# One semaphore wait moved ahead of the first layer norm, in a four-layer kernel paced by selective scans

**Trace summary.** One profiled execution on the slowest core, in us unless ns is written; L12 is line 12 of the kernel. 1 busy time (PEld: TensorE's weight loads), 2 busy tenths in 40 slices (PEclk: granted clock), 3 DMA queues, 4 the chain that ended last, 5 costly groups with the idle time before them and its releaser, 6 DMA issues.

```text
span 3821.3 us, 64705 instructions
## 1 busy us (share of the span) xinstructions
PE 3254.7 (85%) x22078; PEld 2679.1 (70%) x22078; DVE 2825.9 (74%) x3590; ACT 2918.7 (76%) x6624; POOL 2856.1 (75%) x3087
## 2 busy tenths in 40 slices
PE   5577788889888989989888999889888999987876
PEld 2456677777777778777777778777777778775643
DVE  0467778778787878778787878789687888784721
ACT  0568788888888898888888888888888888884522
POOL 0387989878787888878787888889787888882600
PEclk9799999999999999999999999999999999998976
DMA  3122222222222222212122222222122222221100
GB/s 158 52 56 76 78 71 77 71 62 82 62 73 65 78 69 69 73 61 84 58 75 65 78 66 69 75 63 84 57 75 63 78 69 69 71 67 35 42 2 10
DMA packets 140808, 257.09 MB, mean 67 GB/s; under 512 B 15905, under 2 KB 33313, under 8 KB 140081
## 3 DMA queue, kind: packets, MB, share of 16 engines
q1 hardware_dynamic: 140482, 252.95, 21.5%
HBM read 233.16 MB, written 5.05 MB: 62 GB/s over the span
## 4 chain that ended last, share of the span: by engine, by line
PE 41%; ACT 23%; DVE 13%; issue 8%; POOL 7%; DMA 2%; SPq 0%; DVEq 0%; POOLq 0%; ACTq 0%
PE ps_b L565 8%; ACT decay L630 8%; PE ps_y L593 7%; POOL g L684 5%; DVE hst L669 5%; PE ps_v L756 5%; ACT dbut L640 4%; PE ps_x L756 3%; PE ps_x L762 3%; PE ps_x L1265 2%; POOL dbut L649 2%; PE ps_x L1290 2%; ACT pT L1344 2%; PE ps_x L765 2%; DVE xn_a L742 2%
## 5 line engine op out<-in xcount | busy, mean ns | idle before, releaser
L684 POOL TENSOR_TENSOR g<-hst,c_bc 128x512 f32<-128x512 f32 x1536 | 1989.6, 1296 | 562.2 <-PE ps_y L593 397.5
L669 DVE TENSOR_TENSOR_SCAN hst<-decay,ps_b 128x512 f32<-128x512 f32 x1536 | 1830.8, 1211 | 493.8 <-ACT decay L630 213.3
L630 ACT ACTIVATE decay<-delta,acoef 128x256 f32<-128x256 f32 x3072 | 1376.7, 498 | 7.6 <-DVE hst L669 7.3
L565 PE MATMUL ps_b<-ident,dbut 128*128 128x128 f32 x6144 | 951.7, 278 | 270.1 <-DVE hst L669 143.1
L649 POOL TENSOR_TENSOR dbut<-dut,bcm 128x256 f32<-128x256 f32 x1536 | 973.5, 634 | 206.3 <-ACT dut L855 206.3
L565 PEld LDWEIGHTS ps_b<-ident,dbut 128*128 128x128 f32 x6144 | 712.5, 143 | 352.9 <-issue 214.5
L593 PE MATMUL ps_y<-ident,g 128*128 128x128 f32 x6144 | 948.4, 278 | 6.9 <-POOL g L684 4.2
L593 PEld LDWEIGHTS ps_y<-ident,g 128*128 128x128 f32 x6144 | 747.6, 143 | 137.1 <-issue 41.3
L640 ACT ACTIVATE dbut<-dut,bcm 128x256 f32<-128x256 f32 x1536 | 766.8, 500 | 53.8 <-PE ps_b L565 50.0
L1290 PE MATMUL ps_x<-qT,kT 18*128 18x256 f32 x1024 | 158.6, 430 | 17.4 <-ACT pT L1344 16.6
L1344 ACT ACTIVATE pT<-ps_x 128x1024 f32<-128x1024 f32 x128 | 129.3, 1010 | 53.7 <-PE ps_x L1300 48.3
(11 more groups left out here) (192 smaller groups left out, 4076.6 us busy)
## 6 DMA issues: line engine op xcount, KB each, us to landing
c_bc<-c_rows SPq DMA_DIRECT2D x768, 256.0 KB, 3.2
rows_bc<-mod_rows SPq DMA_DIRECT2D x16, 384.0 KB, 4.3
weights<-in_weights_dram SPq DMA_DIRECT2D x1, 5792.0 KB
ada_w<-in_ada_w_dram SPq DMA_DIRECT2D x1, 5120.0 KB
x<-in_x_dram SPq DMA_DIRECT2D x16, 256.0 KB, 3.8
x0p<-x SPq DMA_DIRECT2D x16, 256.0 KB, 2.3
xr<-x SPq DMA_DIRECT2D x16, 256.0 KB, 3.7
x<-x SPq DMA_DIRECT2D x16, 256.0 KB, 2.6
```

Of the source, the lines that this page charges most:

```text
L565: last = nc.tensor.matmul(ps_b[:, u % 2, e * T + t * P:e * T + (t + 1) * P], dbut[:, u % NDBU, t, e * P:(e + 1) * P], ident[:, :], is_tran ...
L630: last = nc.scalar.activation(decay[:, u % (DA_AHEAD + 2), e, :], delta[s][:, eb, :], ACT.Exp, scale=acoef[:, s, eb, n:n + 1])
L669: nc.vector.tensor_tensor_scan(line(hst[:, u % NHST, :, :].rearrange("p e t -> p (e t)")), line(decay[:, u % (DA_AHEAD + 2), :, :].rearran ...
L684: nc.gpsimd.tensor_tensor(g[:, u % NG, :, :], hst[:, u % NHST, :, :], c_bc[:, k % NCB * CHUNK + n % CHUNK, :].unsqueeze(1) .broadcast_to([ ...
```

**Old kernel.**

- median of 3 runs: 3829.97 us (3823.02 to 3835.18)
- profiled execution, its own time: 3823.02 us
- profiled execution, span: 3821.3 us
- PE busy: 3254.7 us (85%)
- DVE busy: 2825.9 us (74%)
- ACT busy: 2918.7 us (76%)
- POOL busy: 2856.1 us (75%)
- mean granted TensorE clock: 0.951 of full speed

**Reference program.**

```python
def _L0_cond_ref(x, c, ...):              # x (16, 256, 256), c (16, 512)
    ada = silu(c) @ Wada.T + bada
    shift, scale, gate = jnp.split(ada, 3, axis=1)
    x_ssm = _ln(x, norm1_g, norm1_b)                               # first norm: needs x only
    x_ssm = x_ssm * (1.0 + scale[:, None, :]) + shift[:, None, :]  # needs the modulation rows
    skip = x_ssm
    x_ssm = _ln(x_ssm, norm2_g, norm2_b)
    mz = einsum('bsd,ed->bse', x_ssm, Wz) + bz
    mx = einsum('bsd,ed->bse', x_ssm, Wx) + bx
    z1 = _ssm(mz @ Wc1.T + bc1, ...)                # h = dA_t * h + dBu_t; y = einsum('ben,bn->be', h, C_t)
    z2 = flip(_ssm(flip(mz @ Wc2.T + bc2), ...))
    out = (silu(mx) * (z1 + z2)) @ Wf.T + bf + skip
    return x + gate[:, None, :] * out

x = _L0_cond_ref(...); x = _L1_cond_ref(...)        # layer 1: a third _ssm, 512 channels, 16 states
x = _L2_cond_ref(...); x = _L3_cond_ref(...)
```

**Modification.** The wait for the modulation rows goes in front of the statistics, and the layout loops are shorter.

VectorE's wait for the `rows_bc` load stands at tick -2, behind the wait for `x0` and ahead of the statistics, instead of at tick 8 ahead of the modulation. `TICKS` is 2 x `DRAIN` = 224 past the last base where it was 448. The last place of the last stage lies 211 past that base (`l3`, SP), so every generator still comes to its end, and no engine instruction comes from the ticks that are cut.

```diff
         def l0_in_vector(dve, ch, b, at):
             yield next(at)
             dve.wait_ge(S["x_in"], nth("x_in", b, 16))
+            dve.wait_ge(S["row_in"], nth("row_in", b, 16))
...
             norm_stats(ch, b, "a1", x0)
             yield next(at)
-            dve.wait_ge(S["row_in"], nth("row_in", b, 16))
             ch.done(norm_scale(dve, b, "a1", modulate))
             norm_stats(ch, b, "a2", xa)
...
         BASE[LAST + 1] = BASE[LAST] + DRAIN
         BASE[LAST + 2] = BASE[LAST + 1] + DRAIN
-        TICKS = BASE[LAST + 2] + 4 * DRAIN
+        TICKS = BASE[LAST + 2] + 2 * DRAIN
```

**Estimate beforehand.** The prediction took VectorE's stop for the x0 load to be on the path. About 15 us of longer stops less about 3 us made good gave 3830 + 12 = 3842 us, range 3831 to 3850 us.

**Effect.** New time over old: 1.0077, so slower.

| | before | after |
|---|---|---|
| median, 10 runs each | 3820.9 us (3808.76 to 3841.75) | 3852.53 us (3836.92 to 3867.51) |
| ratio | 1 | 1.0077, interval 1.0050 to 1.0103 |
| profiled execution, span | 3821.3 us | 3850.0 us |
| mean granted TensorE clock | 0.951 | 0.947 |

The changed kernel is 0.77% slower, 31.6 us by the medians: about twice the 15 us that the stop was to grow by. Both programs execute the same instructions, 64705 of them. The busy time hardly moves (DVE 2825.9 to 2824.3 us, ACT 2918.7 to 2918.2 us, POOL 2856.1 to 2854.6 us), but for PE, which does the same 22078 matmuls in 3267.6 us instead of 3254.7.

A forecast was written before the change was run, and what follows sets the result against it.

The forecast's parts named there:

- VectorE already waits at the x0 load, on the path: At the statistics of x0: VectorE waits for the x0 load in 15 of 16 elements, 49.6 us in all, on the path.
- All of the rows load's delay lengthens the stop, 0.94 us each, 14.1 us in all: At the x0 statistics: the rows load ends about 0.94 us after x0, lengthening 15 stops by 14.1 us, about 15 with the first.
- The wait taken away at tick 8 and the shorter loops give nothing back: At tick 8 no wait stood, as the rows had landed; shorter layout loops drop no instruction; both change nothing.
- The sum, 15 us of longer stop less 3 us made good: Whole kernel: 15 us of longer stops, about 3 us made good as buffers refill where another engine paces, 12 us net.

**Why the prediction had the way right and the size too small.**

**The main cause.** The change makes VectorE wait for the modulation rows as well as for x0 in 15 of 16 batch elements, 68.4 us instead of 49.6. That costs in two ways. The stop is longer, and TensorE, which waits for the scans, stands idle 3.4 to 5.3 us at a stretch instead of 2.2 to 4.0; behind such a gap its granted clock drops from 2.4 to 1.2 GHz, after 12 of 13 stops against 7 of 13 before. The clock makes about 16 to 23 of the 31.6 us (0.77%), half or more, and the length the rest. With 20 zero transposes put into the gap, and the stop itself still 65.0 us, the kernel took 3827.95 us instead of 3852.53; that gives back 24.6 us. The same filling, with 16 transposes, gave the kernel before a little too (3812.31 us, 0.1% by the ratio and 8.4 us by the medians), as it also had some falls. What is left between the two filled kernels is what the longer stop costs without most of its falls: 15.6 us by the medians, 0.17% or 6.5 us by the ratios; taken from 31.6 us and from 0.77%, that leaves 16 and 23 us for the clock. Each ratio is known to about 0.2%, so neither split is sharp. The clocks of the single runs say much the same. Over 11 runs the changed kernel has a mean clock of 0.9468, over 34 runs the kernel before has 0.9519, which is 410 and 368 us at 1.2 GHz. Among those 34 runs, each microsecond more at 1.2 GHz went with 0.45 us more time, so the 42 us come to an estimated 19 us.

**"VectorE already waits at the x0 load, on the path" was right.** The stop is in the chain of waits in both traces. With both loads issued four ticks earlier, so that it was gone, both kernels ran 29 us faster than before (0.9923 and 0.9925), and the moved wait then made no difference.

**"All of the rows load's delay lengthens the stop, 0.94 us each, 14.1 us in all" was right in kind and somewhat small.** It measured 18.8 us, 1.25 us each. The rows took 4.5 us to land in the new trace by the median, and no longer 4.3; four of the stops were 5.4 to 6.0 us long.

**"The wait taken away at tick 8 and the shorter loops give nothing back" was right.** With the loads early, before and after differ by 1.5 us (3793.98 and 3795.49), inside their intervals.

**The sum, 15 us of longer stop less 3 us made good, failed: it left out the clock, and that put the measured time outside the range.** The 12 us it gives for the length lie within what the length measured, 6.5 to 15.6 us. What failed is that the length was the whole sum: the clock behind the longer stop was put at nothing, and it measured 16 to 23 us. The page of the kernel before showed a mean clock of 0.951, and its long rounds (218 us beside 211 us) were in the trace. What one fall behind the stop costs is seen in single rounds: 214.98 us with a stop of 4.32 us and that one fall, 211.55 us in the filled kernel with a stop of 4.18 us and none, 3.4 us apart. (Rounds of 218 us have three falls more, further on.) How much of the length is made good stays open. Rounds in which the clock never left 1.00 took 209.80 us with no stop, 210.91 with one of 2.78 us, and 211.55 with one of 4.18 us, so that the last 1.4 us of stop cost 0.6. But over twelve rounds the two filled kernels, with the same 68 us at 1.2 GHz, lie 14.4 us apart for 11.5 us more of stops.

**The base hid part of the miss, by luck.** The forecast was added to 3830 us, the median of three runs; ten runs gave 3820.9. The time missed the forecast of 3842 us by 10.5 us, but the change itself was put at 12 us and cost 31.6. A sum of 12 us on the measured base is 3833 us.

The mean clock says how much time TensorE spends at 1.2 GHz: 2 x (1 - 0.951) x 3821.3 = 374 us before, 2 x (1 - 0.947) x 3850.0 = 408 us after, 2 x (1 - 0.953) x 3828.0 = 360 us with the gap filled.

**VectorE's hold is enough, without the transfer.** The kernel before with its first statistics taken twice, about 0.9 us per element and no wait moved, took 3857.88 us (1.0085), with falls behind 11 of 13 stops.

The Trainium skill, in "TensorE: Matmul & The Clock Gate", section "HAM oscillation — how this bites in real kernels", describes the same course: a wait for a DMA leaves TensorE idle, its clock drops, and the next stretch of work begins slow. This case's traces agree: 18 matmuls in 3.5 us at 0.51 behind a gap of 3.57 us, 31 at 1.00 behind a gap of 2.16 us.

**What stays open.** The clock also falls at some places 70 to 115 us behind the stop's load, in all kernels and in changing number, and in the last part of the kernel: the two kernels with early loads, which do the same work, had profiled spans of 3799.6 us at a mean clock of 0.950 and of 3783.3 us at 0.955. So two single traces can lie 16 us apart by chance. In the profiled pair of before and after, the falls right behind the stops go from 7 to 12, but TensorE spends only 10 us more at 1.2 GHz in the twelve rounds (106 and 116 us), as later falls are two fewer, and 24 us more behind the last x0 load (180 and 203), where only one stop is longer. Whether the change brings on those late falls, or the one trace had more of them by chance, isn't shown. The share of the clock is known for the kernel as a whole (16 to 23 us) and not fall by fall.

**What to carry to other kernels.**

When a wait on the path grows, ask how long TensorE will be idle behind it, and read the granted clock right after today's waits, short and long ones apart; if the longest ones already show it falling, add the price of a fall, read from rounds with one and without, to the length (here 3.4 us a round). Put a wait no earlier than its data are used, and issue a load early enough that its first user never meets it: four ticks on the issue were worth 0.77% here, and the position of the wait then no longer mattered. Where a gap can't be closed, harmless matmuls in it can buy the clock back.

**What the runs showed of the hardware.**

- In the kernel before, the clock parted by the length of the gap: the six stops with 2.16 to 2.34 us of TensorE idle at a stretch were followed by a clock of 1.00, and behind the seven with 2.44 us or more it was lower (0.83 or 0.66 over ten microseconds). In the changed kernel the gaps were 3.37 to 5.34 us and 12 of 13 had a fall. It isn't a rule of the length alone: a gap of 3.57 us in the changed kernel and, with the statistics taken twice, gaps of 3.10 and 3.32 us had none, while one of 2.27 us in the kernel before with its gaps filled had one. Windows view of the kernel before, ten microseconds behind a stop with 2.73 us of idle (0.83), beside the 1.00 behind the one with 2.34 us shown with the early loads above:

```profile
1974.28:1984.28 10.00, 7.45 (x47) 6.23 (x48) 7.37 (x10) 4.40 (x11) 7.38 (x9) 0.83 0.24 59
```

- TensorE transposes of a tile of zeros, whose result changes nothing, were enough to keep the clock at 1.00 behind 11 of 13 stops in the changed kernel, where 1 of 13 kept it without them.
- The clock explains much of the spread between runs of one program: of ten timed runs of the changed kernel the fastest (3836.92 us) had a mean clock of 0.950, and the slowest (3867.51 us) 0.944.
